# The FP4 feed-forward of a Flamingo layer pair: down product one block later and in halves, a PSUM bank of its own for up, x stored and loaded by tiles

### What does this kernel compute?

```python
# _L1_xattn_ref, its end: summary is one row for each of the 16 sequences
y = Z + summary
...  # layer norm of y, times gamma, plus beta
# _L1_ffn_ref: packed FP4 weights with a scale for each 128 inputs and each output, I = 1408
w_gu = _dequant_fp4(gate_up_packed, gate_up_scales, GROUP_SIZE)
w_down = _dequant_fp4(down_packed, down_scales, GROUP_SIZE)
gate_up = jnp.einsum('bsh,oh->bso', x, w_gu)
gate, up = (gate_up[..., :I], gate_up[..., I:])
h = jax.nn.silu(gate) * up
y = jnp.einsum('bsi,hi->bsh', h, w_down)
rms = jnp.sqrt(jnp.mean(y * y, axis=-1, keepdims=True) + EPS)
return y / rms
...
x = x + jnp.tanh(g_xattn[1]) * _L1_xattn_ref(_layernorm(x), ...)
x = x + jnp.tanh(g_ffn[1]) * _L1_ffn_ref(_layernorm(x), ...)
```

### What was edited?

TensorE's order within block b is now: gate groups 0 to 2, two of four tiles of the down product of block b-2, gate group 3, the other two tiles, up product. In block 0 the two last blocks' down products of the row group before are done (block 9 in halves, block 10 whole), and the transposes stand before the up product of block 10. The ring has three banks and holds only gate groups (and transposes); the up product has its own bank, pU. VectorE multiplies by up one block later, at the start of the next block, and splits h between gate groups 2 and 3; the buffers' parity runs on across row groups. add_y and the squares move into the next row group's blocks 1 and 0, and the squares have their own buffer. x is stored and loaded in four tiles of 256 KB instead of 1 MB, and the mixing begins at block 2. The low part of the weights drops the columns of gate, which nothing read.

```diff
-    USES = 60
+    RING = 3
+    USES = FB * DB + GT
...
+        squares = m.sbuf("y_squares", [P, 2, D])
-        pR = [m.psum(f"p3R{i}") for i in range(4)]
+        pR = [m.psum(f"p3R{i}") for i in range(RING)]
+        pU = m.psum("p3U")
...
+        def parity(slot, b):
+            return (slot * FB + b) % 2
+        def two_blocks_ago(eng, sem, n, b):
+            if b >= 2:
+                wait_item(eng, sem, n, per=FB, of=b - 2)
+            else:
+                wait_item(eng, sem, n, back=1, per=FB, of=FB - 2 + b)
+        def last_block(body, b):
+            if b:
+                return 1, lambda n, slot: body(n, slot, b - 1)
+            return 2, lambda n, slot: body(n, slot, FB - 1)
...
         # SyncE
             def store(n, slot):
-                wait_item(sp, y_added, n, per=GT)
-                sp.dma_start(x_out[n], X[:, slot]).then_inc(stored[slot], 16)
+                for t in range(GT):
+                    wait_item(sp, y_added, n, per=GT, of=t)
+                    sp.dma_start(x_out[n][:, t], X[:, slot, t]).then_inc(stored[slot][t], 16)
...
-                    wait_slot(sp, stored[j], base + j, j, U)
-                    load(base + (j + U), j)
+                    for t in range(GT):
+                        wait_slot(sp, stored[j][t], base + j, j, U)
+                        load_tile(base + (j + U), j, t)
...
         # VectorE
-            between = {1: mix_1, 2: mix_2, 3: mix_3, 4: mix_4, 6: mix_6, 7: mix_7, 8: mix_8, 9: mix_9}
+            between = {1: mix_3, 2: mix_1, 3: mix_2, 5: mix_4, 6: mix_6, 7: mix_7, 8: mix_8, 9: mix_9}
...
-                stages.append((1, lambda n, slot, b=b: hidden(n, slot, b)))
+                stages.append(last_block(product, b))
+                stages.append((1, lambda n, slot, b=b: gate_group(n, slot, b, 1)))
+                stages.append((1, lambda n, slot, b=b: gate_group(n, slot, b, 2)))
+                stages.append(last_block(h_part, b))
+                stages.append((1, lambda n, slot, b=b: gate_group(n, slot, b, 3)))
+                if b == 1:
+                    stages.append((2, add_y))
                 stages.append((1, first_group(weights, b + AHEAD)))
                 if b in between:
                     stages.append((0, between[b]))
-                stages.append((1, lambda n, slot, b=b: hidden_2(n, slot, b)))
...
-            run_pipeline(dve.Fori, NG, U, 2, stages + [(0, x_part), (1, add_y), (0, first_chunks(weights, LATER))])
+            run_pipeline(dve.Fori, NG, U, 2, stages + [(0, x_part), (0, first_chunks(weights, LATER))])
...
         # ScalarE
                 stages.append((1, lambda n, slot, b=b: first_scaled(n, slot, b)))
+                stages.append(last_block(h_part, b))
                 stages.append((1, lambda n, slot, b=b: silu(n, slot, b)))
+                if b == 0:
+                    stages.append((2, squares_of))
...
         # TensorE, gate
-                    if b and g < DB - 1:
-                        wait_item(pe, gate_ready, n, per=FB * (DB - 1), of=(b - 1) * (DB - 1) + g)
-                    elif b:
-                        wait_item(pe, h_ready, n, per=FB, of=b - 1)
+                    before, group = divmod(b * DB + g - RING, DB)
+                    if before >= 0 and group == 0:
+                        wait_item(pe, first_ready, n, per=FB, of=before)
+                    elif before >= 0:
+                        wait_item(pe, gate_ready, n, per=FB * (DB - 1), of=before * (DB - 1) + group - 1)
...
         # TensorE, up
-                wait_item(pe, first_ready, n, per=FB, of=b)
+                if b:
+                    wait_item(pe, h_ready, n, per=FB, of=b - 1)
+                else:
+                    wait_item(pe, h_ready, n, back=1, per=FB)
...
         # TensorE, order
-                stages.append((1, lambda n, slot, b=b: gate_up(n, slot, b)))
-                if b:
-                    stages.append((1, lambda n, slot, b=b: down(n, slot, b - 1)))
-            stages.append((0, turn))
-            stages.append((1, lambda n, slot: down(n, slot, FB - 1)))
+                stages.append((1, lambda n, slot, b=b: gate(n, slot, b, (0, 1, 2))))
+                if b == 0:
+                    stages.append((2, lambda n, slot: down(n, slot, FB - 2, halves[0])))
+                elif b >= 2:
+                    stages.append((1, lambda n, slot, b=b: down(n, slot, b - 2, halves[0])))
+                stages.append((1, lambda n, slot, b=b: gate(n, slot, b, (3,))))
+                if b == 0:
+                    stages.append((2, lambda n, slot: down(n, slot, FB - 2, halves[1])))
+                    stages.append((2, lambda n, slot: down(n, slot, FB - 1, range(GT))))
+                elif b >= 2:
+                    stages.append((1, lambda n, slot, b=b: down(n, slot, b - 2, halves[1])))
+                if b == FB - 1:
+                    stages.append((0, turn))
+                stages.append((1, lambda n, slot, b=b: up(n, slot, b)))
```

More of the change, by code:

```diff
@@ L916, in fp4_ffn @@
     U = 2
-    USES = 60
-    assert FB * (DB + 1) + GT <= USES and USES % 4 == 0
+    RING = 3
+    USES = FB * DB + GT
+    assert USES % RING == 0
     BLOCK_COLS = 2 * DB * P + D
@@ L954, in fp4_ffn @@
         consts_loaded = m.sem("consts3_loaded")
-        x_loaded, stored = m.sems("x3_loaded", U), m.sems("x3_stored", U)
+        x_loaded = m.sems("x3_loaded", U)
+        stored = [m.sems(f"x3_stored{i}_", GT) for i in range(U)]
         s_loaded = m.sem("s_loaded")
@@ L971, in gate_w @@
         def gate_w(part, g, b, up):
-            at = b * BLOCK_COLS + (up * DB + g) * P
+            at = b * 2 * CH + g * P if part else b * BLOCK_COLS + (up * DB + g) * P
             return Wp[part][:, at:at + P]
         def down_w(part, b):
-            return Wp[part][:, (b + 1) * BLOCK_COLS - D:(b + 1) * BLOCK_COLS]
+            if part:
+                return Wp[1][:, b * 2 * CH + CH:(b + 1) * 2 * CH]
+            return Wp[0][:, (b + 1) * BLOCK_COLS - D:(b + 1) * BLOCK_COLS]
         def ring(use):
-            return pR[use % 4]
+            return pR[use % RING]
+        def parity(slot, b):
[5 more added lines that the diff above has]
+                wait_item(eng, sem, n, back=1, per=FB, of=FB - 2 + b)
         def value_index(i):
@@ L998, in load, with load_tile @@
             def load(n, slot):
-                sp.dma_start(X[:, slot], x_in[n]).then_inc(x_loaded[slot], 16)
+                for t in range(GT):
+                    load_tile(n, slot, t)
+            def load_tile(n, slot, t):
+                sp.dma_start(X[:, slot, t], x_in[n][:, t]).then_inc(x_loaded[slot], 16)
             def load_summary(n):
@@ L1050, in _ @@
             for j in range(U):
-                wait_slot(sp, stored[j], NG - U + j, j, U)
+                for t in range(GT):
+                    wait_slot(sp, stored[j][t], NG - U + j, j, U)
         @block.vector
@@ L1105, in mix_1 @@
             def mix_1(n, slot):
-                wait_slot(dve, x_loaded[slot], n, slot, U)
+                wait_slot(dve, x_loaded[slot], n, slot, U, dmas=GT)
                 statistics(X[:, slot], n, 0)
@@ L1159, in x_part, with gate_group, product, h_part @@
                                       XT[0][:, slot, :, t * P:(t + 1) * P].bitcast(F32), ALU.subtract).then_inc(x_lo, 1)
[L1161 to L1172, removed]
+            def gate_group(n, slot, b, g):
+                h = parity(slot, b)
+                if g == 1:
+                    wait_item(dve, first_ready, n, per=FB, of=b)
+                else:
+                    wait_item(dve, gate_ready, n, per=FB * (DB - 1), of=b * (DB - 1) + g - 2)
+                wait_item(dve, group_ready, n, per=FB * DB, of=b * DB + g)
+                dve.scalar_tensor_tensor(out=H[:, h], in0=ring(b * DB + g)[:], scalar=gate_s[:, b * DB + g:b * DB + g + 1],
+                                         in1=H[:, h], op0=ALU.mult, op1=ALU.add).then_inc(gate_ready, 1)
+            def product(n, slot, b):
+                h = parity(slot, b)
                 wait_item(dve, silu_ready, n, per=FB, of=b)
                 wait_item(dve, gu_ready, n, per=FB, of=b)
-                dve.tensor_tensor(H[:, h], H[:, h], ring(b * (DB + 1) + DB)[:], ALU.mult).then_inc(h_ready, 1)
+                dve.tensor_tensor(H[:, h], H[:, h], pU[:], ALU.mult).then_inc(h_ready, 1)
+            def h_part(n, slot, b):
+                h = parity(slot, b)
                 wait_item(dve, h_hi, n, per=FB, of=b)
@@ L1237, in w_lo @@
                 wait_item(pool, whi_ready, j)
-                pool.tensor_tensor(Wp[1][:, i * CH:(i + 1) * CH], value[:, j % 2], Wp[0][:, i * CH:(i + 1) * CH].bitcast(F32),
+                pool.tensor_tensor(Wp[1][:, j * CH:(j + 1) * CH], value[:, j % 2], Wp[0][:, i * CH:(i + 1) * CH].bitcast(F32),
                                    ALU.subtract).then_inc(wlo_ready, 1)
-            between = {1: rstd_1, 3: shift_x, 4: rstd_2, 8: rstd_3}
+            between = {2: rstd_1, 3: shift_x, 5: rstd_2, 8: rstd_3}
```

(70 more changed lines are left out.)

### What does the profiler show before the change?

One profiled execution on the slowest core, in us unless ns is written; L12 is line 12 of the kernel. 1 busy time (PEld: TensorE's weight loads), 2 busy tenths in 40 slices (PEclk: granted clock), 3 DMA queues, 4 the chain that ended last, 5 costly groups with the idle time before them and its releaser, 6 DMA issues. The chain is left out here.

```text
span 2456.6 us, 29060 instructions
## 1 busy us (share of the span) xinstructions
PE 2122.1 (86%) x9458; PEld 1714.4 (70%) x9458; DVE 1764.6 (72%) x2864; ACT 608.8 (25%) x1087; POOL 830.1 (34%) x682
## 2 busy tenths in 40 slices
PE   4565656589999999999999999955889989999998
PEld 3454545368888888888888888844667767777776
DVE  6889896766777677767776777647766766766754
ACT  4444443411111111111111111102322222222222
POOL 4767675633333333333333333323310110110100
PEclk8777777889999999999999999987999999999999
DMA  4243431000000000000000000012110010010000
GB/s 159 94 138 98 132 102 64 18 1 18 18 9 17 17 17 9 18 17 17 9 17 17 17 13 13 9 54 71 36 43 21 23 43 16 29 43 9 26 18 17
DMA packets 55087, 92.85 MB, mean 38 GB/s; under 512 B 4403, under 2 KB 16819, under 8 KB 54980
## 3 DMA queue, kind: packets, MB, share of 16 engines
q1 hardware_dynamic: 54980, 91.62, 11.4%
HBM read 66.41 MB, written 25.20 MB: 37 GB/s over the span
## 5 line engine op out<-in xcount | busy, mean ns | idle before, releaser
L851 POOL TENSOR_TENSOR h_quantised<-h_quantised,rounders 128x512 f32<-128x512 f32 x128 | 165.6, 1294 | 622.1 <-DVE h_quantised L557 622.1
L801 DVE TENSOR_TENSOR h_quantised<-h_quantised,pUp 128x512 f32<-128x512 f32 x128 | 87.8, 686 | 251.6 <-ACT h_quantised L756 251.6
L1168 DVE SCALAR_TENSOR_TENSOR h<-p3R,gate_scales,h 128x512 f32<-128x512 f32 x264 | 198.1, 750 | 70.6 <-ACT h L1266 56.8
L756 ACT ACTIVATE h_quantised<-pGate 128x512 f32<-128x512 f32 x128 | 76.8, 600 | 679.4 <-PE pHT L723 667.5
L111 PE MATMUL pY<-downT_hi,hT_hi 128*128 128x512 f32 x512 | 211.0, 412 | 1.6 <-DVE hT_lo L814 1.6
L111 PE MATMUL pGate<-gate_upT_hi,xT_hi 128*128 128x512 f32 x512 | 202.8, 396 | 1.5 <-DVE xT_lo L819 1.5
L111 PE MATMUL pScores<-q_hi,k_hi 128*128 128x512 f32 x128 | 66.7, 521 | 158.8 <-DVE q_lo L399 126.8
L111 PE MATMUL pY<-downT_hi,hT_lo 128*128 128x512 f32 x512 | 201.3, 393 | 0.0
L111 PE MATMUL pY<-downT_lo,hT_hi 128*128 128x512 f32 x512 | 200.9, 392 | 0.0
L111 PE MATMUL pGate<-gate_upT_lo,xT_hi 128*128 128x512 f32 x512 | 200.2, 391 | 0.0
L111 PE MATMUL pGate<-gate_upT_hi,xT_lo 128*128 128x512 f32 x512 | 200.2, 391 | 0.0
(11 more groups left out here) (170 smaller groups left out, 5130.0 us busy)
## 6 DMA issues: line engine op xcount, KB each, us to landing
x_tiles<-in_x SPq DMA_DIRECT2D x16, 512.0 KB, 3.4
ctx_tiles<-in_ctx SPq DMA_DIRECT2D x16, 512.0 KB, 3.8
ctx_transposed<-in_ctxT SPq DMA_DIRECT2D x16, 512.0 KB, 4.8
w_tiles<-in_gate_up_w SPq DMA_DIRECT2D x16, 512.0 KB, 6.4
x_after_attention<-x_tiles SPq DMA_DIRECT2D x16, 512.0 KB, 7.4
x_tiles<-x_after_attention SPq DMA_DIRECT2D x32, 256.0 KB, 2.7
x_after_mx_ffn<-x_tiles SPq DMA_DIRECT2D x32, 256.0 KB, 2.0
x_groups<-x_after_mx_ffn SPq DMA_DIRECT2D x8, 1024.0 KB, 5.8
```

The costliest lines, as they stand in the source:

```text
L756: act.activation(V[:, c % 2], pG[c % 2][:], ACT.Silu).then_inc(silu_ready, 1)
L801: dve.tensor_tensor(V_, V_, pU[c % 2][:], ALU.mult).then_inc(h_ready, 1)
L851: pool.tensor_tensor(V_, V_, M[:], ALU.subtract).then_inc(sub, 1)
L1168: dve.scalar_tensor_tensor(out=H[:, h], in0=ring(b * (DB + 1) + g)[:], scalar=gate_s[:, b * DB + g:b * DB + g + 1], in1=H[:, h], op0=ALU.m ...
```

### How fast was the old version?

| what | value |
|---|---|
| time, median of 3 runs | 2457.76 us (2453.95 to 2458.05) |
| profiled execution, its own time | 2458.81 us |
| its span | 2456.6 us |
| granted TensorE clock, mean | 0.935 of full speed |
| busy: PE, PEld, DVE, ACT, POOL | 86%, 70%, 72%, 25%, 34% |
| first gate matmul of the FP4 stage | 1676.8 us |
| store of 1 MB: last addition to x ends, span ends | 2451.8 us, 2456.6 us |

### Faster or slower?

The edit saved 2.7% of the run time.

| | before | after |
|---|---|---|
| time, median | 2456.95 us (2453.95 to 2458.05, 4 runs) | 2390.56 us (2389.87 to 2393.44, 4 runs) |
| ratio, 95% interval | 1 | 0.9734 (0.9717 to 0.9751) |
| span of the profiled execution | 2456.6 us | 2388.0 us |
| its mean granted clock | 0.935 | 0.941 |
| VectorE busy, over the span | 1764.6 us | 1755.8 us |

The kernel became 66 us faster. VectorE's work stayed nearly what it was, and the number of matmuls (9458) did not change, so the time came out of waits and not out of work. To see which, both FP4 stages are cut at the same marks: the first gate matmul, the first transposes of a next row group, the last such transposes, the last down matmul, the end. Each row runs from one mark to the next. First the windows of the kernel before; columns are those of the earlier trace rows, with the granted clock third from the end.

The account below looks back on a forecast made before the run. The prediction took TensorE to bound the changed stage, with about 97 us of waits; 46 us from seven row groups, about 11 from the first and 2 from the tail sum to 59 us, giving 2399 us, range 2383 to 2420 us.

Parts of the forecast that it names:

- The plan of the sum: Both FP4 stages: row group needs 82.1 us of matmuls plus 1.9 us of transposes; about 97 us are waits, 59 us won.
- The waits of a plain group lie at its start: Start of plain row groups: TensorE waits 1.39 us behind the addition of y and 1.93 us at block 2 behind mixing.
- Each wait gets a block of slack: Plain row groups: separate up bank, down product two blocks old and spread additions give slack; 6.5 of 8 us won.
- 6.5 us from each of seven plain groups, 46 us: Seven row groups after the first: 6.5 of some 8 us of waits won in each, 46 us together.
- 11 us from the first group, where VectorE becomes the limit: First row group, where TensorE waited 20.4 us for weights being dequantised: about 11 us won, VectorE then limits.
- 2 us from the tail: The 12.7 us tail at the kernel's end: 2 us won, as stores go by tiles.
- x's slot in SBUF is freed only in block 1 of the next row group: Before block 2's mixing: full waits for x, some 11 us in six groups, eat 66 us, giving 2465 us; slower 0.03.

### Why was the prediction right, and where its reasons were not?

The forecast was 2399 us, from 2383 to 2420, with faster at 0.94; measured were 2390.56 us. The plan of the sum held: TensorE at its pace needs 84 us for a row group of 512 rows, and most of what it took beyond that could be won. Three parts of the change were to win it: the up product in a bank of its own, a down product two blocks old, and the additions on the other engines spread. In the plain row groups, that is all but the first, in which the weights are dequantised, the last of them, with the mixing moved on, brings most of the gain.

**The main cause.** In the kernel before, the squares of y and their addition to x stood at the end of a row group on ScalarE's and VectorE's queues, ahead of the next group's first gate sums, and the mixing for the group after, with its wait for x, stood ahead of the product of gate and up in block 1. Each engine does its work in the order of its queue: in one row group VectorE added y to x from 1989.2 to 1991.9 us and only then summed the gate groups, and TensorE waited 1.39 us for a bank that they free. In all, TensorE waited 1.39, 1.39, 0.65, 0.50, 1.93 and 0.50 us at the start of that row group. With only these pieces moved one or two blocks on and x sent in tiles, and with TensorE's order, the four banks and the product left as they were, the kernel took 0.9818 (0.9802 to 0.9834) of its time: about 45 of the 66 us. A period, from the transposes of one row group to those of the next, fell from 93.19 to 86.13 us; the full change has 85.10. Mixing and x alone give 3.0 us of it (the whole kernel 0.9935), squares and addition 4.0 more, of which about 0.7 are a higher TensorE clock. The clock did not make the gain itself: before the change a period took 92.66 us at a granted clock of 1.00 and of 0.96 alike.

**Point by point.**

- The waits of a plain group lie at its start, behind the addition and the mixing: right. With both moved on alone, those waits are gone from TensorE's timeline; with the mixing moved on alone, only the waits behind the addition are left.
- Each wait gets a block of slack from the up bank, from a down product two blocks old and from the additions' being spread: for plain groups only the last of the three is shown to count. Without the up bank and the older down product 7.06 of the 8.09 us of a period are won. Put back in the changed kernel, TensorE's old order cost 52 us (2442.84 us); there the transposes and the gate groups share three banks instead of four, and TensorE waited 1.31 us for one transpose and 1.70 us for the first scaled gate group. So the new order mostly pays for the bank that the up product takes out of the ring; this is read from those waits, and no run has the new order with four banks.
- 6.5 us from each of seven plain groups, 46 us: undersized. Six periods gave 8.1 us each, 48.5 us, and the last group 6.5 us more, 55 us. The loss of a plain group had been read as 8 us from an average over five groups of which the last has no successor to prepare; between transposes it was 9.2 us, of which 1.1 are left.
- 11 us from the first group, where VectorE becomes the limit: measured 13.5 us, and VectorE was then busy for 88.25 of 95.75 us. Its waits for ScalarE there fell from 21.6 us to 3.5. This part comes with the product and the split of h one block later, and the bank that lets up wait for it: with the other engines' pieces alone the first group stayed at 117.19 us, and with TensorE's old order in the changed kernel it was still 98.33. The granted clock in the stretch rose from 0.90 to 0.96; how much of the 13.5 us is the clock's, the runs do not show. Which of lag and bank does it was not tried; the lag cannot be had without the bank in this layout.
- 2 us from the tail: 1.9 us.
- x's slot in SBUF is freed only in block 1 of the next row group, and its store and the load of the next x could eat the gain: the danger was real and did not come true because of two parts of the change. VectorE waits up to 2.9 us for x in block 2, and no wait of TensorE above 0.4 us follows. With 1 MB transfers the wait is up to 7.0 us and the kernel 38 us slower than the changed one; with mixing from block 1 it is 57 us slower, nearly the whole gain. The prediction priced the danger at VectorE's wait alone; in fact TensorE waited less than VectorE (4.3 us a group with 1 MB transfers), and the slower matmuls behind its wait brought the loss to 6.3 us a group.

### What carries over to other kernels?

Where an engine works its queue in order and the bottleneck runs without a gap in most blocks, look at the few blocks with gaps, and ask what stands ahead of the late instruction on the feeding engine: work that nobody waits for yet can be put behind it, and this, with smaller transfers of x, gave two thirds of the gain here. When work moves to a later block, everything that it frees starts later too (here the slot of x), so the transfer behind it may need smaller pieces. A wait of the bottleneck can cost more than its length, as TensorE's 4.3 us did that came to 6.3 with the slower matmuls behind them; where TensorE waits for others anyway, slower matmuls cost nothing, as in the periods of 92.66 us. Parts of one change depend on each other: undoing the order on TensorE in the changed kernel cost 52 us, while leaving it out of the change cost, with all else that it goes with, about 21; so do one part alone on the old kernel as well as undoing it in the new one.

### What did the runs show of the hardware?

**TensorE's longer waits were followed by slower matmuls.** With x in 1 MB transfers TensorE waited 4.43 us in one row group. Its next ten matmuls started some 0.43 us apart, at a granted clock of 0.50 (1.2 GHz, the lower of its two levels); some 4.5 us after the wait they started 0.23 us apart again, at 1.00 (2.4 GHz). That made about 2 us more. With mixing from block 1, waits of 7.5 us a group went with a granted clock of 0.93 to 0.96 over each period, against 1.00 in the changed kernel.

**Operations of VectorE and GpSimd that both read two inputs from SBUF slow each other when they run at the same time.** In the first row group before the change, the four operations of VectorE that centre and scale z took 2.74 us with GpSimd idle. Two subtractions of GpSimd took 2.51 us, later, beside gate sums of VectorE, which read one input from PSUM (2.46 us for three, 2.31 in a later row group):

```profile
1753.37 2.74 DVE L1134 SCALAR_TENSOR_TENSOR z_group<-z_group,mean_var,gamma_bc 128x512 f32<-128x512 f32 x4
...
1758.48 2.51 POOL L1238 TENSOR_TENSOR fp_w_lo<-fp_values,fp_w_hi 128x512 fp32r<-128x512 f32 x2 [8.94 <-ACT fp_w_hi L1306]
```

After the change they fall together, and take 4.78 and 3.34 us:

```profile
1743.16 4.78 DVE L1162 SCALAR_TENSOR_TENSOR z_group<-z_group,mean_var,gamma_bc 128x512 f32<-128x512 f32 x4
1743.39 3.34 POOL L1274 TENSOR_TENSOR fp_up_down_w_lo<-fp_values,fp_w_hi 128x512 fp32r<-128x512 f32 x2 [4.64 <-ACT fp_w_hi L1337]
1748.69 0.47 PE L111 MATMUL p3U<-x3T_hi,fp_w_hi 128*128 128x512 f32 x1 [1.96 <-DVE h L1203]
```

The stretch of 4.78 us is close to the sum of the two apart, 5.25 us, so they hardly overlapped, in the one group in which VectorE is the limit. The same happens there twice more, at 1714 and 1754 us (4.79 and 4.78 us instead of 2.73), and each time VectorE's next product comes late and TensorE waits 1.96 or 1.97 us for it. These three waits are all of the 5.9 us for which up waits for its bank in this group. With the product some 2 us earlier, as it would be without the slowing, they would be gone by an estimate from these rows; no run tried it. The Trainium skill says in "SBUF — State Buffer", Who interferes with whom, that a VectorE instruction with two SBUF inputs contends with a GpSimd instruction that reads SBUF, over a pair of ports that one of them holds for a whole instruction; these rows agree.
